# Token mix by two scaled copies of the weights, filler matmuls, and a new order of all work in a small vision tower

### What is the reference?

```python
x_prev = jnp.concatenate([zeros, x[:, :-1, :]], axis=1)
xr = mu_r * x + (1.0 - mu_r) * x_prev
xk = mu_k * x + (1.0 - mu_k) * x_prev
r = jax.nn.sigmoid(jnp.einsum('btc,dc->btd', xr, W_r))
k = jnp.einsum('btc,dc->btd', xk, W_k)
out = r * jnp.einsum('btc,dc->btd', jnp.square(jax.nn.relu(k)), W_v)
```

```python
dt = jax.nn.softplus(dt_in * dt_w[:, 0] + dt_b)
dA = jnp.exp(dt[..., None] * A)
x_scaled = (xb * dt)[..., None] * Bp[..., None, :]
_, h = jax.lax.associative_scan(comb, (dA, x_scaled), axis=1)
y = jnp.einsum('bldn,bln->bld', h, Cp) + xb * D_param
```

### What does the change do?

xr and xk are no longer made. Instead W_r and W_k are each scaled once, at the start, into two copies, one with mu and one with 1 - mu, and the products with x and with the tokens before are summed in PSUM. This takes four ScalarE and four VectorE instructions out of each image and doubles the matmuls of r and k. TensorE gets 17 filler matmuls per image, into columns of a bank that nobody reads, in slots 5, 8, 9, 12 and 13. The slots of many steps are moved, and the order of the steps in a slot is another one on all five queues. The PSUM banks keep their users, but with new slots they are handed on in another order.

```diff
+AT_WARM = (5, 8, 9, 12, 13,)
+WARM = (4, 4, 4, 3, 2,)
-AT_LOAD = -41
+AT_LOAD = -39
...
-AT_DT_LOAD = -11
-AT_SOFT = (-9, -9, -8, -8,)
+AT_DT_LOAD = -8
+AT_SOFT = (-10, -9, -9, -9,)
 AT_U = -7
+AT_IN = -2
+AT_TIMES = 1
+AT_DECAY = -1
...
-AT_Y_STATS = 19
-AT_Y_STD = 20
+AT_Y_STATS = 18
+AT_Y_STD = 21
...
-AT_MIX = 30
...
-AT_ATT = 61
-AT_ATT_STD = 61
-AT_ATT_NORM = 60
+AT_ATT = 62
+AT_ATT_STD = 63
+AT_ATT_NORM = 62
...
-AT_MOE_STATS = 87
-AT_MOE_STD = 88
+AT_MOE_STATS = 86
+AT_MOE_STD = 86
...
         @block.gpsimd
...
                     for k in range(GROUPS):
-                        for s, q in at(k - 1):
+                        for s, q in at(k + AT_IN):
                             inputs(s, q, k)
...
         @block.tensor
...
+            def keep_busy(n):
+
+                for _ in range(n):
+                    mm(YB[0:TB, BLK * P:BLK * P + T], lhsT=idn[:, 0:TB], rhs=win[:, 0, 0:T], start=False, stop=False,
+                       skip_group_check=True)
...
+            def mix_gates(s):
+
+                pe.wait_ge(where["h1T"].drained, where["h1T"].count("h1T", s))
+                o = free("r", s)
+                for k in range(BLK):
+                    for c in range(DC):
+                        for w, now in ((wr, 1), (wrb, 0)):
+                            at = now + k * TB
+                            last = mm(o[0:TB, k * D:(k + 1) * D], lhsT=h1T[:, c, at:at + TB], rhs=w[:, c, :],
+                                      start=(c == 0 and now == 1), stop=(c == DC - 1 and now == 0))
+                last.then_inc(where["r"].filled, 1)
+
             def mix_keys(s):
                 o = free("k", s)
                 for m in range(DC):
                     for k in range(DC):
-                        last = mm(o[:, m * T:(m + 1) * T], lhsT=wk[:, k, m * P:(m + 1) * P], rhs=xk[:, k, :],
-                                  start=(k == 0), stop=(k == DC - 1))
+                        for w, now in ((wk, 1), (wkb, 0)):
+                            last = mm(o[:, m * T:(m + 1) * T], lhsT=w[:, k, m * P:(m + 1) * P], rhs=h1T[:, k, now:now + T],
+                                      start=(k == 0 and now == 1), stop=(k == DC - 1 and now == 0))
                 last.then_inc(where["k"].filled, 1)
...
                     for s, q in at(AT_RK):
-                        pe.wait_ge(mix_step, 4 * (s + 1))
-                        token_major(s, "r", xr, wr)
+                        mix_gates(s)
                         mix_keys(s)
...
         @block.scalar
...
-            def tokens_before(s):
-
-                act.wait_ge(h1T_copied, s + 1)
-                for dst, om in ((xr, omr), (xk, omk)):
-                    for m in range(DC):
-                        go(dst[:, m, :], h1T[:, m, 0:T], ACT.Copy, scale=om[:, m:m + 1]).then_inc(before_step, 1)
...
         @block.vector
...
-            def token_mix(s):
-
-                bank = where["h1T"]
-                for i, (dst, mu) in enumerate(((xr, mur), (xk, muk))):
-                    for m in range(DC):
-                        dve.wait_ge(before_step, 4 * s + 2 * i + m + 1)
-                        last = v.scalar_tensor_tensor(out=dst[:, m, :], in0=bank.tile[:, m * T:(m + 1) * T],
-                                                      scalar=mu[:, m:m + 1], in1=dst[:, m, :], op0=ALU.mult,
-                                                      op1=ALU.add).then_inc(mix_step, 1)
-                dve.wait_ge(mix_step, 4 * (s + 1))
-                dve.sem_inc(bank.drained, 1)
...
+            for w, wb, mu, om in ((wr, wrb, mur, omr), (wk, wkb, muk, omk)):
+                for c in range(DC):
+                    v.tensor_scalar(wb[:, c, :], w[:, c, :], om[:, c:c + 1], None, ALU.mult).then_inc(const_ready, 1)
+            dve.wait_ge(const_ready, 15)
+            for w, mu in ((wr, mur), (wk, muk)):
+                for c in range(DC):
+                    v.tensor_scalar(w[:, c, :], w[:, c, :], mu[:, c:c + 1], None, ALU.mult).then_inc(const_ready, 1)
```

More of the change, by code:

```diff
@@ L53 @@
 SLOPE = 0.2
-AT_LOAD = -41
-AT_PATCH = (-30, -30, -26,)
+AT_WARM = (5, 8, 9, 12, 13,)
+WARM = (4, 4, 4, 3, 2,)
+AT_LOAD = -39
+AT_PATCH = (-30, -29, -26,)
 AT_PATCH_OUT = (-29, -28, -25,)
@@ L70 @@
 AT_XPROJ_OUT = -14
-AT_PROJ_STORE = -12
-AT_DT_LOAD = -11
-AT_SOFT = (-9, -9, -8, -8,)
+AT_PROJ_STORE = -13
+AT_DT_LOAD = -8
+AT_SOFT = (-10, -9, -9, -9,)
 AT_U = -7
-AT_B = (-2, -4, -1, 0,)
-AT_C = (-1, -2, 0, 0,)
+AT_IN = -2
+AT_TIMES = 1
+AT_DECAY = -1
+AT_B = (-2, -5, -1, 0,)
+AT_C = (-1, -2, 1, 0,)
 AT_Y_OUT = (6, 9, 12, 17,)
@@ L89 @@
 AT_OUT_NORM = 27
-AT_H1T = 28
+AT_H1T = 29
 AT_H1T_OUT = 30
-AT_MIX = 30
 AT_RK = 32
 AT_RK_OUT = 33
-AT_KSQ = 34
+AT_KSQ = 33
 AT_V = 35
@@ L99 @@
 AT_FFN_STD = 38
-AT_FFN_NORM = 39
+AT_FFN_NORM = 40
 AT_H2T = 40
-AT_H2T_OUT = 43
+AT_H2T_OUT = 42
 AT_QK = 42
@@ L109 @@
 AT_AV = (52, 53, 56, 58,)
-AT_ATT = 61
-AT_ATT_STD = 61
-AT_ATT_NORM = 60
+AT_PR = (45, 47, 49, 51,)
+AT_MAX = (46, 47, 49, 52,)
+AT_PROBS = (48, 49, 51, 53,)
+AT_PT = (50, 52, 54, 57,)
+AT_MEET = (53, 54, 57, 59,)
+AT_ATT = 62
+AT_ATT_STD = 63
+AT_ATT_NORM = 62
 AT_H3T = 64
-AT_H3T_OUT = 64
+AT_H3T_OUT = 65
 AT_GATE = 66
@@ L120 @@
 AT_WS_OUT = 72
-AT_GATE_STORE = 71
+AT_GATE_STORE = 73
 AT_GATE_LOAD = 73
-AT_H3T2 = 76
+AT_H3T2 = 75
 AT_SCALE = (76, 76, 77, 78,)
-AT_PAIR = (77, 77, 78, 80,)
+AT_PAIR = (77, 77, 78, 79,)
 AT_ACC_OUT = 80
 AT_MOE_T = 85
-AT_MOE_STATS = 87
-AT_MOE_STD = 88
+AT_MOE_STATS = 86
+AT_MOE_STD = 86
 AT_MOE_NORM = 88
@@ L213, in vit_tower @@
         wk = sb("wk", [P, DC, D])
+        wrb = sb("wrb", [P, DC, D])
+        wkb = sb("wkb", [P, DC, D])
         wv = sb("wv", [P, DC, D])
@@ L259, in vit_tower @@
         h1T = sb("h1T", [P, DC, 1 + T])
-        xr = sb("xr", [P, DC, T])
-        xk = sb("xk", [P, DC, T])
         rs = sb("rs", [TB, BLK, D])
@@ L326, in vit_tower @@
         prod_used = sem("prod_used")
-        h1T_copied = sem("h1T_copied")
         gates_stored = sem("gates_stored")
@@ L339, in vit_tower @@
         y3_ready = sem("y3_ready")
-        before_step = sem("before_step")
-        mix_step = sem("mix_step")
         ksq_ready = sem("ksq_ready")
@@ L360, in vit_tower @@
         W_ALL = 16 * len(loads)
-        CONSTS = 16
+        CONSTS = 24
         def schedule(eng, step):
@@ L416, in at @@
                         return live(b, par, g, slot)
[L418 to L421, removed]
+                    for s, q in at(AT_PROJ_STORE):
+                        store_proj(s)
                     for ng in range(GC):
@@ L429, in step @@
                             spread_rows(s, Cb[:, n0:n0 + NG, :], 1 + STATES + n0, NG, C_landed[ng])
+                    for s, q in at(AT_GATE_STORE):
+                        store_gates(s)
                     for s, q in at(AT_GATE_LOAD):
                         spread_gates(s)
-                    for s, q in at(AT_PROJ_STORE):
-                        store_proj(s)
+                    for s, q in at(AT_STORE):
+                        store_out(s)
+                    for s, q in at(AT_LOAD):
+                        load(s)
                     for s, q in at(AT_DT_LOAD):
@@ L436, in step @@
                         spread_rows(s, dtin[:].rearrange("p (o t) -> p o t", o=1), 0, 1, dtin_landed)
-                    for s, q in at(AT_STORE):
-                        store_out(s)
             for dst, src in loads:
@@ L491, in at @@
                         return live(b, par, g, slot)
+                    for s, q in at(AT_FFN_STD):
+                        inverse_std(s, "ffn")
                     for k in range(GROUPS):
-                        for s, q in at(k - 1):
+                        for s, q in at(k + AT_IN):
                             inputs(s, q, k)
[L496 to L499, removed]
+                    for s, q in at(AT_MOE_STD):
+                        inverse_std(s, "moe")
+                    for s, q in at(AT_ATT_STD):
+                        inverse_std(s, "att")
                     for s, q in at(AT_U):
                         make_u(s, q)
+                    for s, q in at(AT_OUT_STD):
+                        inverse_std(s, "out")
                     for s, q in at(AT_KSQ):
@@ L504, in step @@
                         tt(ka[:], ka[:], ka[:], ALU.mult).then_inc(ksq_ready, 1)
+                    for s, q in at(AT_Y_STD):
+                        inverse_std(s, "y")
                     for k in range(GROUPS):
-                        for s, q in at(k + 1):
+                        for s, q in at(k + AT_TIMES):
                             times_c(s, k)
@@ L721, in at @@
                         return live(b, par, g, slot)
+                    for s, q in at(AT_WARM[0]):
+                        keep_busy(WARM[0])
+                    for s, q in at(AT_WARM[3]):
+                        keep_busy(WARM[3])
                     for s, q in at(AT_H3T2):
@@ L726, in step @@
                         turn_y(s)
+                    for s, q in at(AT_WARM[2]):
```

(130 more changed lines are left out.)

### What did one profiled run look like?

One profiled execution on the slowest core, in us unless ns is written; L12 is line 12 of the kernel. 1 busy time (PEld: TensorE's weight loads), 2 busy tenths in 40 slices (PEclk: granted clock), 3 DMA queues, 4 the chain that ended last, 5 costly groups with the idle time before them and its releaser, 6 DMA issues.

```text
span 5520.7 us, 91938 instructions
## 1 busy us (share of the span) xinstructions
PE 4738.8 (86%) x31488; PEld 4137.2 (75%) x31488; DVE 3737.4 (68%) x7504; ACT 3925.5 (71%) x9282; POOL 4455.6 (81%) x3336
## 2 busy tenths in 40 slices
PE   4788889888888888888888888888888888888887
PEld 3677777777777777777777777777777777777776
DVE  3667666667677667667677677676776776766663
ACT  4777777777777777776777777777776777776752
POOL 4988888888888888888888888888888888887860
PEclk7889989999999999999999999999999999999887
DMA  4222222222222222222222222222222222222110
GB/s 105 63 47 60 68 55 56 71 50 61 67 54 61 66 56 61 61 60 61 55 67 61 55 64 64 55 62 66 55 62 66 55 58 69 55 57 70 41 39 24
DMA packets 730609, 328.76 MB, mean 60 GB/s; under 512 B 631543, under 2 KB 655393, under 8 KB 729889
## 3 DMA queue, kind: packets, MB, share of 16 engines
q1 hardware_dynamic: 730144, 322.89, 24.0%
HBM read 307.88 MB, written 14.90 MB: 58 GB/s over the span
## 4 chain that ended last, share of the span: by engine, by line
DVE 35%; PE 26%; ACT 26%; issue 9%; POOL 3%; SPq 1%; DMA 0%; DVEq 0%; ACTq 0%; POOLq 0%
DVE X L1070 14%; PE G L699 8%; ACT dA L873 6%; PE YB L579 4%; DVE xbs L1047 3%; DVE nmx L1117 3%; PE SB L658 3%; PE G L619 2%; PE G L671 2%; ACT dt L854 2%; ACT soft L854 2%; ACT y L888 2%; DVE hg L1186 2%; ACT pT L952 2%; ACT pr L937 2%
## 5 line engine op out<-in xcount | busy, mean ns | idle before, releaser
L1070 DVE TENSOR_TENSOR_SCAN X<-dA,X 128x392 f32<-128x392 f32 x2048 | 1875.7, 958 | 1203.7 <-ACT dA L873 1165.0
L474 POOL TENSOR_TENSOR X<-X,Cb 128x784 f32<-128x784 f32 x1024 | 1894.7, 1850 | 4.2 <-DVE X L1070 4.2
L464 POOL TENSOR_TENSOR X<-u,Bb 128x784 f32<-128x784 f32 x1024 | 1895.3, 1851 | 2.2 <-DMA Bb<-proj_rows 2.1
L873 ACT ACTIVATE dA<-dt,negA 128x195 f32<-128x195 f32 x4096 | 1524.0, 417 | 303.3 <-DVE X L1070 263.5
L579 PE MATMUL YB<-idn,X 128*98 128x128 f32 x8192 | 1152.7, 289 | 33.3 <-POOL X L474 33.3
L579 PEld LDWEIGHTS YB<-idn,X 128*98 128x98 f32 x8192 | 973.6, 136 | 138.4 <-POOL X L474 116.8
L699 PE MATMUL G<-hg,we 128*128 128x196 f32 x4096 | 771.9, 348 | 49.8 <-DVE hg L1186 49.6
L699 PEld LDWEIGHTS G<-hg,we 128*128 128x128 f32 x4096 | 730.3, 203 | 61.1 <-issue 58.4
L556 PE MATMUL SB<-hT,win 128*128 128x196 f32 x2048 | 454.9, 386 | 184.2 <-ACT pT L952 170.6
L556 PEld LDWEIGHTS SB<-hT,win 128*128 128x128 f32 x2048 | 415.4, 226 | 214.0 <-ACT hT L808 192.3
L671 PE MATMUL G<-vs,pT 98*98 98x33 f32 x4096 | 428.0, 262 | 130.7 <-DVE att L1134 113.0
(11 more groups left out here) (147 smaller groups left out, 7379.4 us busy)
## 6 DMA issues: line engine op xcount, KB each, us to landing
Bb<-proj_rows SPq DMA_DIRECT2D x256, 392.0 KB, 4.4
Cb<-proj_rows SPq DMA_DIRECT2D x256, 392.0 KB, 3.8
Gb<-gate_rows SPq DMA_DIRECT2D x64, 784.0 KB, 4.7
px<-in_x SPq DMA_DIRECT2D x1024, 36.8 KB
out<-ob SPq DMA_DIRECT2D x64, 196.0 KB
dtin<-proj_rows SPq DMA_DIRECT2D x64, 98.0 KB, 2.8
we<-in_w_e SPq DMA_DIRECT2D x1, 2048.0 KB
proj_rows<-pj SPq DMA_DIRECT2D x64, 25.3 KB
```

Of the source, the lines that this page charges most:

```text
L464: tt(X[(GROUPS * s + g) % RING][:], u[q % 2][:, c:c + 1, :].broadcast_to([P, NG, T]), Bb[:, NG * ng:NG * (ng + 1), :], ALU.mult).then_inc( ...
L474: tt(t[:], t[:], Cb[:, n0:n0 + NG, :], ALU.mult).then_inc(prod_ready, 1)
L873: last = go(dA[i % DRING][:, j, 1:T], dt_[q % 2][:, c, 1:T], ACT.Exp, scale=negA[:, c, n:n + 1])
L1070: v.tensor_tensor_scan(t, dA[i % DRING].rearrange("p n t -> p (n t)"), t, 0.0, ALU.mult, ALU.add).then_inc(scan_done, 1)
```

### How long did it take before?

| | us |
|---|---|
| median of 3 runs | 5539.83 (5514.9 to 5540.97) |
| profiled execution, time / span | 5522.53 / 5520.7 |
| granted TensorE clock, mean of the span | 0.917 |
| PE busy | 4738.8 (86%) |
| POOL busy | 4455.6 (81%) |
| ACT busy | 3925.5 (71%) |
| DVE busy | 3737.4 (68%) |
| start of the first and last scan | 77.0 and 5337.0 |

### Did it help?

Faster: a run takes 2.4% less time than it did.

| | before | after |
|---|---|---|
| median, us | 5540.4 (4 runs) | 5406.65 (4 runs, 5401.65 to 5408.59) |
| ratio, 95% interval | | 0.9764 [0.973, 0.9798] |
| granted TensorE clock of the profiled execution | 0.917 | 0.98 |
| start of the first and last scan, us | 77.0, 5337.0 | 79.6, 5206.2 |
| period of one image, from these, us | 82.2 | 80.1 |

The account below looks back on a forecast made before the run. No engine was taken as full; handovers between in-order queues set the 82.2 us period. Shorter GpSimd waits save 3.1 us per image, 64 x 3.1 = 200 us, so 5540 - 200 = 5340 us, range 5140 to 5550 us.

Parts of the forecast that it names:

- GpSimd loses 11.3 us per image in two waits: GpSimd's waits for attention rstd (459.0 us) and last softplus piece (261.6 us): 7.5 us per image removed, 3.1 off the period.
- 17 fillers at about 0.18 us each add 3.1 us: On TensorE: the filler matmuls were claimed to add 3.1 us of work per image.
- The doubled products add at most 1.94 + 1.49 = 3.4 us: On TensorE: r and k products with twice the matmuls, at most 1.94 + 1.49 us more per image.
- Most of these 6.5 us, fillers and doubled products together, is hidden or paid back: On TensorE: added work lands cheaply in idle gaps and fillers hold the clock, so most of 6.5 us costs nothing.
- The relief of ScalarE and VectorE: The mix leaves both engines: two pairs of 0.81 us per image off ScalarE, as many multiplications off VectorE.
- The strongest way to the other side: TensorE becomes the limit: half of 6.5 us lengthens the period, about 5640 us; chance of slower 0.16.

### Why was the prediction right, and which terms were mis-sized?

The time fell as forecast, to 5406.65 us where 5340 us was the likeliest case: 2.1 us per image instead of 3.1. The main cause is stated in three numbers. The new plan alone (the slots and orders, with the mix left on ScalarE and VectorE and no fillers) took 5422.21 us (0.9808 of before). On it, the fillers took off 208 us, because they keep TensorE's clock whole. The mix in the weights gave 193 us of that back, because its doubled matmuls stand in the chain that sets the period. With the plan and the fillers, but with the mix left on ScalarE and VectorE, the kernel took 5214.08 us (0.9429).

That the sum came out within its range was in part luck. Its only gain was 200 us from shorter waits of GpSimd; the plan alone gained 106 us, and not by that reckoning. The fillers and the doubled products were left out of it as hidden or paid back. Together they did come to nearly nothing, 5422.21 to 5406.65 us, but as two large terms of opposite sign.

- *GpSimd loses 11.3 us per image in two waits; two thirds of it goes, and less than half of that shortens the period.* The waits went as said, 459.0 to 176.0 us and 261.6 to 65.9 us, together 7.5 us per image. But they were no sum from which to work out a gain. GpSimd's work is fixed (4455.6 us before, 4456.8 after), so its total idle time is the span less that work, and can only fall as much as the span does: it fell from 5520.7 - 4455.6 = 1065 us to 5405.4 - 4456.8 = 949 us, just as the span did. Single waits move freely within it: with the square of k asked for one slot later, its wait fell by 218 us, other waits grew by 208 us, and the time stayed (5402.6 us).
- *What the plan did instead.* It gained 106 us where 200 us were counted, and TensorE's share of the chain rose from 26% before to 54% with the plan alone. One difference is shown: 16 matmuls that wait for a copy on ScalarE stand in the chain of the new plan, and beside it in the old one, and the fillers shorten them by 1.68 us in both plans. That fits with the fillers' worth, 43 us in the old plan and 208 us in the new one, though they also stood at other places within their slots. Which of the many moved slots made the 106 us was not tried, and their cause stays open.
- *17 fillers at about 0.18 us each add 3.1 us.* Mis-sized by half: each filler call is two matmul records in the trace (2176 = 64 x 34), as each call of the k product is, with 423.4 us of records in all, 6.6 us per image. It did no harm, since only 0.66 us per image of them lies in the chain.
- *The doubled products add at most 1.94 + 1.49 = 3.4 us.* Their size was right: 3.04 us were added in the chain.
- *Most of these 6.5 us, fillers and doubled products together, is hidden or paid back.* This is the step that failed, for one of its two halves. The fillers paid more than they cost: two stretches of TensorE's chain, 16 and 32 matmuls long, became 1.68 us shorter each, and a third 1.16 us. The doubled products paid nothing back: the chain holds 6.10 us of them in place of 3.06 us, all of the 3.04 us added. Issuing the old products twice, with the mix left on ScalarE and VectorE, gave 5401.14 us, so the matmuls account for the cost and the rest of the new mix for nothing that can be measured.
- *The relief of ScalarE and VectorE* (four instructions each per image) was not measurable: apart from the set-up and the semaphores, those eight instructions are all that the kernel with the old products issued twice and the kernel after differ in on the two engines, 5401.14 against 5406.65 us with overlapping intervals of the ratios.
- *The strongest way to the other side*, a TensorE that becomes the limit, was half of what happened: TensorE has the largest part of the chain now, 53%, and the mix in the weights without fillers came out slower than before (5598.23 us, 1.0124). Its price was too low by its own words: half of 6.5 us is 3.2 us, which makes 64 x 3.2, about 208 us, and not the 64 x 1.6 that the sum of 5640 us has. The doubled products alone cost 3.0 us per image.

### What carries over to other kernels?

Ask of each added instruction whether its place lies in a gap of its engine or in the chain, and cost the two differently: here 6.6 us of fillers per image, all but 0.66 us of them in TensorE's gaps, took 3.3 us off the mean period, while 3.04 us of matmuls in its full stretch cost 3.0 us. The idle total of an engine with fixed work tells nothing of a gain, since it only mirrors the span; read the chain for what the period is made of. When a change has several parts, run them apart: here the mix in the weights cost 193 us of the fillers' 208 us, and the sum hid it.

### What did the runs show of the hardware?

In these runs a gap of TensorE was paid for behind it. In the kernel with the new plan alone, 2.81 us of idle time ahead of 16 matmuls, in a window with 1.56 us of 5.02 busy, stood before a stretch of 5.01 us at a granted clock of 0.66, and the matmuls took 4.57 us; with fillers in the gap they took 2.89 us. In the kernel before, the same 16 matmuls took the same two times without and with fillers.

A gain in clock was no measure of a gain in time: the mean clock rose by 0.03 to 0.95 in the old plan and by 0.06 to 0.98 in the new, and the time fell by 43 and 208 us.

ScalarE loads its function tables twice per image, ahead of the softplus's logarithm (64 times in the span) and ahead of the next exponential (63 times). The timeline of the kernel after:

```profile
2013.05 1.28 ACT L904 ACT_TABLE_LOAD   x1
...
2016.42 1.28 ACT L915 ACT_TABLE_LOAD   x1
```

The Trainium skill (ScalarE: Activation LUTs, What ACT_TABLE_LOAD costs) gives about 1283 ns for one load; the trace agrees with 1.28 us. The instruction behind each starts 0.02 us after the load has ended. Both loads lie in the chain of the kernel after, ahead of its run of TensorE pieces, and no run took them out.
